# Order of the first norm's pieces on VectorE and ScalarE, and of a weight load, in a vision-transformer layer

**Profile.** How to read it: one execution, slowest core, us unless ns; L and a number is a source line. 1 busy time by engine, 2 the same in 40 slices (tenths; PEclk the granted TensorE clock), 3 DMA queues, 4 the chain that set the end, 5 groups by cost and what they waited for, 6 DMA issues and landing times. The chain is left out here.

```text
span 1988.0 us, 52474 instructions
## 1 busy us (share of the span) xinstructions
PE 1740.0 (88%) x17731; PEld 1554.5 (78%) x17731; DVE 1482.3 (75%) x3796; ACT 1111.3 (56%) x2261; POOL 1223.7 (62%) x1653
## 2 busy tenths in 40 slices
PE   2689999999999999999999999835999999897986
PEld 2578788788888888788888787625999998897986
DVE  3468888888888888888888897446998555464554
ACT  1246666666666666666666665413555556464553
POOL 3446667777777778777777776350223665564674
PEclk9789999999999999999999999557999999998998
DMA  2344556666666666666666665555222665841652
GB/s 80 110 110 142 156 151 190 192 180 194 177 192 195 176 191 196 170 197 194 175 193 193 180 189 142 156 153 194 81 81 83 230 206 159 293 154 52 181 130 51
DMA packets 156452, 321.62 MB, mean 162 GB/s; under 512 B 40618, under 2 KB 98195, under 8 KB 156205
## 3 DMA queue, kind: packets, MB, share of 16 engines
q1 hardware_dynamic: 130508, 277.68, 46.5%
q0 software_dynamic: 25696, 40.79, 7.8%
HBM read 358.31 MB, written 124.48 MB: 243 GB/s over the span
## 5 line engine op out<-in xcount | busy, mean ns | idle before, releaser
L1081 DVE TENSOR_REDUCE s_row_max<-psum 100x4 f32<-100x800 f32 (+2 forms) x320 | 282.0, 898 | 17.5 <-PE psum L655 15.9
L1296 POOL TENSOR_TENSOR s_rstd<-s_var_eps,s_minus_half 100x2 f32<-100x2 f32 x192 | 137.2, 714 | 237.5 <-DVE s_var_eps L1026 234.5
L902 ACT ACTIVATE s_p_k<-psum 100x800 f32<-100x800 f32 (+2 forms) x320 | 240.5, 775 | 68.7 <-PE psum L683 68.7
L1658 POOL DMA_INDIRECT out_rows<-s_c_y,s_c_idx_out x106 | 107.2, 1011 | 228.9 <-DVE s_c_y L1854 203.5
L177 PE MATMUL psum<-s_w_first 128*100 128x192 f32 x768 | 205.6, 268 | 36.8 <-DVE s_w_first L976 34.3
L1331 POOL TENSOR_SCALAR_AFFINE_SELECT s_p_k<-s_p_k 100x400 f32<-100x400 f32 (+2 forms) x320 | 194.1, 617 | 68.4 <-DVE s_xs L1013 35.0
L179 PE MATMUL psum<-s_w_first 128*100 128x192 f32 x768 | 200.5, 261 | 0.0
L178 PE MATMUL psum<-s_w_first 128*100 128x192 f32 x768 | 199.9, 260 | 0.0
L1837 DVE TENSOR_TENSOR s_c_act_lo<-s_c_act,s_c_act_hi 128x512 fp32r<-128x512 f32 x159 | 107.6, 692 | 118.0 <-ACT s_c_act_hi L1812 116.5
L1805 ACT ACTIVATE s_c_act<-psum,s_c_b 128x256 f32<-128x256 f32 x318 | 132.8, 468 | 104.9 <-DMA s_c_b<-in_b 47.8
L1357 POOL DMA_INDIRECT sorted_rows<-s_packed,s_pos_common x128 | 136.7, 1068 | 79.2 <-issue 50.4
(11 more groups left out here) (274 smaller groups left out, 6137.2 us busy)
## 6 DMA issues: line engine op xcount, KB each, us to landing
s_c_w<-w_parts SPq DMA_DIRECT2D x35, 1536.0 KB
s_c_w<-w_parts SPq DMA_DIRECT2D x35, 1152.0 KB
s_x_in<-in_x SPq DMA_DIRECT2D x64, 600.0 KB, 5.4
s_w_first<-w_parts SPq DMA_DIRECT2D x19, 1536.0 KB
s_q_stack<-qk_dram SPq DMA_DIRECT2D x384, 75.0 KB, 2.6
s_k_stack<-qk_dram SPq DMA_DIRECT2D x384, 75.0 KB, 2.6
s_u_w<-w_parts SPq DMA_DIRECT2D x18, 1536.0 KB
s_c_rows<-sorted_rows SPq DMA_DIRECT2D x53, 452.0 KB, 3.5
```

The lines of the kernel that those rows point to most:

```text
L902: ins = act.activation(dst.rearrange("p (s a) q -> p a s q", a=2), t_banks[:, :, at0:at0 + (b - a) * n].rearrange("p a (s q) -> p a s q", ...
L1081: ins = dve.tensor_reduce(rmax[at.u % 2][:, t, 0:HEADS].rearrange("p (a s) -> p a s", a=2)[:, :, a:b], s_banks[:, :, at0:at0 + (b - a) * n ...
L1296: pool.tensor_tensor(rstd[n][:], var_eps[n][:], half[:], ALU.pow).then_inc(root_done[n], 1)
```

**Old kernel.**

| what | value |
|---|---|
| median of 3 runs | 1994.73 us (1992.58 to 2000.82) |
| the profiled execution's own time | 1989.76 us, span 1988.0 us |
| busy in the span: TensorE, VectorE, GpSimd, ScalarE | 88%, 75%, 62%, 56% |
| busy in 600 to 800 us: TensorE, VectorE, GpSimd, ScalarE | 189.25, 175.20, 152.91, 127.96 us of 200 |
| busy in 1800 to 1988 us: the same | 148.06, 97.00, 102.28, 90.59 us of 188 |
| granted TensorE clock, 600 to 800 us and 1800 to 1988 us | 1.00 and 0.91 of full speed |

**Computes.**

```python
def reference(x, ...):                       # 64 images 3 x 224 x 224
    h = tok(x)                               # 196 patches + class token, 192 wide: matmul, + pos, layernorm, gamma, beta
    h = h + attn(_layernorm(h))              # 12 heads of 16, rope, causal softmax, projection
    h = h + ffn(_layernorm(h))
    return h

def _L0_ffn_ref(h):
    pc = softmax(h @ Wsc + bsc); route_c = argmax(pc)      # 4 common experts
    dropped = _drop_mask(route_c, max(pc), N / 4)          # those beyond an expert's capacity
    common = _expert_mix(h, route_c, W1c, b1c, W2c, b2c)   # gelu(h @ W1 + b1) @ W2 + b2
    pu = softmax(h @ Wsu + bsu); route_u = argmax(pu)      # 4 unique experts
    unique = _expert_mix(h, route_u, W1u, b1u, W2u, b2u)
    return common + dropped * unique
```

**Change tried.** In the attention part two pieces change places: on ScalarE the rounding of the turned rows goes from the head of a step to the end of the step before, ahead of the third norm's rows (in the following step's count the image that was `i(2)` is `i(1)`); on VectorE the subtraction goes from the end of a step to behind the statistics that open the next. In the unique part the sync engine's load of an expert is cut in two: first-layer weights and bias are fetched for a tile one turn of the loop sooner than second-layer weights and bias.

```diff
@@ ScalarE, attention: step
                     i = s.image
-                    n1_hi(i(2))
                     exps(i(6), 3)
                     norm1_rows(i(1))
...
                     chunk_hi_part(s)
+                    n1_hi(i(1))
                     norm3_rows(i(6))
                     batch_exp(ending(s.n - LAST))
@@ VectorE, attention: step
                     stats1(i(1))
+                    n1_lo(i(2))
                     row_max(i(4), 1)
...
                     sum_rows(i(0), 1)
-                    n1_lo(i(1))
                 run_steps(step)
@@ sync engine, unique experts
-                def fetch(tile):
+                def fetch1(tile):
...
                     since(sp, gelu, tile, 3, -3)
                     sp.dma_start(b1b[p][:], b1[bass.ds(e, 1)].rearrange("e p n -> (e p) n"), cond=new)\
                         .then_inc(b1_loaded[p], 16)
+
+                def fetch2(tile):
+
+                    if tile is None or tile.static and tile.n < 2:
+                        return
+                    e, new, p = entry(sp, tile, 1, ALL_E - 1), entry(sp, tile, 2, 1) > 0, tile.p
                     since(sp, l2, tile, 1, -1)
                     sp.dma_start(w2b[p][:].bitcast(F32).rearrange("p q a n -> p q (a n)"),
...
                 def body(tile):
                     indices(tile(0))
-                    fetch(tile(2))
+                    fetch1(tile(1))
+                    fetch2(tile(2))
                 more = run(sp, body)
                 for i in range(2):
                     reg_wait(sp, idx_loaded[i], more * 16 + 32)
-                    reg_wait(sp, w1_loaded[i], more * 16 + 16)
+                    reg_wait(sp, w1_loaded[i], more * 16 + 16 * (2 - i))
                     reg_wait(sp, w2_loaded[i], more * 16 + 16)
-                    reg_wait(sp, b1_loaded[i], more * 16 + 16)
+                    reg_wait(sp, b1_loaded[i], more * 16 + 16 * (2 - i))
                     reg_wait(sp, b2_loaded[i], more * 32 + 32)
```

**Predicted.** TensorE, busy 189 us of 200, was taken to bound the attention steps, with VectorE the next limit. 1994.7 - 43 (attention waits) - 5 (earlier weight load) = 1947 us, 8 in 10 between 1925 and 1982.

**After the run.** The kernel now needs 2.5% less time.

The changed kernel takes 1945.55 us (median, 1941.69 to 1951.22) against 1995.15 us before: ratio 0.975, 95% interval 0.9718 to 0.9782. The profiled execution took 1945.85 us, span 1944.1 us.

| part | before, us | after, us | difference |
|---|---|---|---|
| attention, to the first common tile | 1348.9 | 1308.5 | -40.4 |
| common experts, to the first unique tile | 471.5 | 477.0 | +5.5 |
| unique experts, to the end | 167.6 | 158.6 | -9.0 |

A forecast was written before the change was run, and what follows sets the result against it.

The forecast's parts named there:

- TensorE sets the step, and three waits are what remains: Attention part: TensorE, busy 189 us of 200, sets the 18.8 us step; waits of 23.6 + 22.0 + 14.5 us remain.
- VectorE's statistics fit into its idle time before the rest: Attention step: VectorE does 1.1 us of statistics in its 1.19 us idle; GpSimd's root starts some 1.7 us sooner.
- ScalarE rounds sooner, the delay of the exponentials falls into its idle time: Attention step: rounding about 0.7 us sooner; exponentials about 1.1 us later, ahead of ScalarE's 2.2 us idle.
- the feared wait for masks: Attention: late exponentials delay GpSimd's masks, TensorE waits over a microsecond more per step, 2015 us; chance of slower 0.05.
- Three quarters of 60.1 us come back, 43 us; VectorE takes the rest: Attention waits: about 0.7 us a step saved, 43 us; VectorE, 88% busy, becomes the next limit.
- The earlier weight load, 5 us: Last part: a new expert's first-layer weights load one tile sooner; of TensorE's 6.8 us wait and more, 5 us saved.

The follow-up runs named there:

- the kernel with the split store: The changed kernel with 4 of 12 stack loads issued while the store of the row maxima is under way: 1927.21 us, ratio 0.9667.

**Why the prediction was right.**

The forecast was 1947 us, the time is 1945.6 us: 49.6 us faster. **The main cause is that in each of the 64 attention steps TensorE no longer waits for pieces of the first norm that other engines had queued behind less urgent work: both swaps alone, with the weight load put back, took 46.7 us off the kernel.** The larger part is VectorE's swap, 38.9 us by itself. The step, between two stores of the row maxima, fell from 18.75 to 17.8 us where nothing else interfered.

- *TensorE sets the step, and three waits are what remains.* Right. The waits for the rounded rows, for the copied attention output and for the rope sums were 14.5, 23.6 and 22.0 us; after the change they are 0.7, 0.3 and 13.7 us. The third hardly shrank where it occurs (0.37 to 0.33 us each); GpSimd gets to the rope sums late by its own list.
- *VectorE's statistics fit into its idle time before the rest.* Right, and shown alone: with only this swap the kernel was 38.9 us faster, and the waits behind the first norm went to 0.2 and 1.0 us, while the one for the rounded rows, untouched, stayed as it was in undisturbed steps (4.3 us in 17 steps, 4.1 us in 16 before). It grew to 34.3 us over the whole part because ScalarE stood 17.0 us for late loads of weights ahead of that rounding.
- *ScalarE rounds sooner, the delay of the exponentials falls into its idle time.* Right for the swap by itself: with it alone the kernel was 31.6 us faster. But the two gains don't add up, 46.7 us together against 38.9 and 31.6 us, and where nothing interfered a step took 17.64 us with VectorE's swap alone and 17.82 us with both. So once VectorE's piece is moved, ScalarE's swap gained nothing in such steps; the run that would tell its worth in the whole kernel, VectorE's swap alone with the sync engine's wait filled, was not made. TensorE did not get the feared wait for masks: it waited for them twice, 5.4 us in all at the end of the part, 5.0 us before.
- *Three quarters of 60.1 us come back, 43 us; VectorE takes the rest.* The number held by two errors that cancel, so it was in part luck, and this is the step that failed. First, the sum under it was too small: 60.1 us is the idle time before matmuls, whereas TensorE's weight loads waited 88.2 us at the same three places. Once the sync engine's wait, told in the next sentences, was filled with other work, about 42 us of the 60.1 us did go, as was forecast, but 55 to 61 us of attention time came back (1348.9 to 1293.5 us and to 1288.0 us in two traces), and with that wait filled in both kernels the two swaps took the time from 1991.5 to 1932.4 us, by 59.1 us. Second, the part that didn't come back was not taken by VectorE. What TensorE still waited for in each step then was GpSimd's sums (18.2 us), and in the kernel as changed it was the sync engine. With the steps a microsecond shorter, the sync engine fell behind: it waits in order for a small store of the row maxima, its large transfers came to stand right ahead of that store, the store took over 5 us in half of the steps instead of 2, and TensorE waited 15.6 us in 12 steps for the maxima, with its clock lower for a while after the four longest. With four loads issued inside that wait, the kernel took 1927.2 us, 18.3 us less than the changed one. The same edit on the kernel before changed nothing (1991.5 against 1993.1 us), so this cost was made by the shorter step.
- *The earlier weight load, 5 us.* Right: with the store's wait out of the way, the kernel took 1927.2 us with it and 1932.4 us without (four runs each, on two chips; 6.0 us when each is taken against the kernel before on its chip). In the kernel as changed it can't be told from the spread (1945.6 and 1947.3 us, the latter from 1939.7 to 1959.7 us).

Open: the common experts, the same in all kernels, took 471.5 to 477.0 us in the traces, 471.5 us both before and in the fastest kernel; the 5.5 us by which they were longer in the changed one belong to no edit, and no run told what moves them. The runs of one kernel lie 10 to 20 us apart in the three kernels whose store of the maxima was late, and 5 to 6 us apart in the two with both swaps and four loads issued inside the wait; but the kernel before, whose store was never late, spans 12 and 14 us on two chips, so nothing here shows that the late store makes them waver.

**What to carry to other kernels.**

Among engines with fixed lists, look for a piece that an engine idles in front of, and see whether the piece behind it is ready and on a longer chain: swapping the two takes no work away and can still pay (here 31.6 and 38.9 us for one swap each). Try each swap alone as well as together, and compare steps that nothing else disturbs: here the second swap made such steps longer, which the medians hid. Read the wait of TensorE from its weight loads as well as from its matmuls. And after a step has become shorter, look at the queue that issues the transfers: here a wait for a small store inside that list was harmless at steps of 18.7 us and cost some 17 us at 17.8 us, when large transfers had come to stand ahead of the small one.

**What the runs showed of the hardware.**

- A small store's completion depended on what was issued ahead of it on the same queue: by the issue of the transfer that waits for it, 1.91 us with nothing large within 2 us ahead, 9.36 us behind six transfers of 192 to 600 KB issued within 4.2 us.
- The granted TensorE clock fell after a single wait of 2.8 us in an otherwise full stretch: 0.66 in the mean over the 5 us from 829 us, 1.00 on both sides. Six turns then took 1.28 us instead of 0.82 us. It fell in the same way after waits of 3.46, 2.46 and 2.19 us. A long wait is not the only way there: in the kernel with the split store the granted clock was 0.60 and 0.54 in the two stretches of 2 us from 1074 us, although TensorE had idled just 0.43 us ahead, and that step took 19.5 us instead of 17.8. The Trainium skill, TensorE: Matmul & The Clock Gate, in its part on the clock gate, gives the two levels as 1.2 and 2.4 GHz; 0.66 in the mean is a stretch at both.
- Idle time before matmuls understated what TensorE lost: 60.1 us by the matmul rows, 88.2 us by the weight-load rows of the same three places, and 55 us of part time came back when 59.5 us of the latter went (61 us when 60.0 us went in a second trace).
